# Placing edge records: SyncE writes part of the nodes' own records row by row, weight mixing moves into placing, and more tiles of the sums are fetched row by row

**Trace summary.** How to read it: one execution, slowest core, us unless ns; L and a number is a source line. 1 busy time by engine, 2 the same in 40 slices (tenths; PEclk the granted TensorE clock), 3 DMA queues, 4 the chain that set the end, 5 groups by cost and what they waited for, 6 DMA issues and landing times. The chain is left out here.

```text
span 9299.6 us, 188785 instructions
## 1 busy us (share of the span) xinstructions
PE 7208.0 (78%) x38181; PEld 4833.4 (52%) x38181; DVE 6019.4 (65%) x20923; ACT 3136.1 (34%) x10551; POOL 6545.5 (70%) x6930
## 2 busy tenths in 40 slices
PE   6555546888897788878788757777677777899999
PEld 4222224443443334433333346656566666799999
DVE  6666645444444444456665567777677777799888
ACT  2222210000020000000000045555466555699998
POOL 3777777777716777767777677777577777477776
PEclk5555557666696766569988877787777777899999
DMA  4222224222254222222222132222222222221121
GB/s 120 89 86 88 86 79 100 55 55 55 54 225 103 55 55 55 55 55 55 54 54 54 48 65 61 61 61 61 50 61 61 61 61 61 83 52 52 52 53 51
DMA packets 326947, 637.93 MB, mean 69 GB/s; under 512 B 148074, under 2 KB 196373, under 8 KB 314392
## 3 DMA queue, kind: packets, MB, share of 16 engines
q0 software_dynamic: 220800, 413.59, 18.4%
q1 hardware_dynamic: 96916, 215.41, 7.0%
q10 hardware_dynamic: 8484, 1.48, 0.1%
HBM read 479.04 MB, written 150.92 MB: 68 GB/s over the span
## 5 line engine op out<-in xcount | busy, mean ns | idle before, releaser
L1195 POOL DMA_INDIRECT relsum_rows<-relation_table,tab_idx x1950 | 1840.1, 944 | 825.1 <-issue 415.8
L1254 PE MATMUL relsum_sums<-relsum_hot,relsum_rows 128*128 128x128 f32 x3900 | 1322.7, 436 | 460.1 <-DMA relsum_rows<-relation_table,tab_idx 405.8
L1254 PEld LDWEIGHTS relsum_sums<-relsum_hot,relsum_rows 128*128 128x128 f32 x3900 | 890.5, 275 | 1449.6 <-DMA relsum_rows<-relation_table,tab_idx 1401.3
L1059 POOL DMA_INDIRECT conv_rows<-tensor_table,src_idx x997 | 942.8, 946 | 405.8 <-issue 220.6
L1195 POOL DMA_INDIRECT gcnsum_rows<-x_table,src_idx x985 | 933.4, 948 | 329.7 <-issue 193.0
L717 POOL DMA_INDIRECT records<-sort_recs,place_rows x968 | 926.8, 957 | 295.2 <-issue 295.2
L1059 POOL DMA_INDIRECT gat2sum_rows<-gat_table,src_idx x977 | 924.4, 946 | 297.9 <-issue 226.3
L1059 POOL DMA_INDIRECT gat1sum_rows<-gat_table,src_idx x977 | 924.1, 946 | 297.9 <-issue 221.7
L1257 PE MATMUL relsum_streamed<-relsum_wide 128*128 128x512 bf16 x1994 | 1108.7, 556 | 0.0
L1207 DVE TENSOR_SCALAR relsum_hot<-relsum_digits,dst_rel,w 128x128 f32<-128x128 f32 x1994 | 809.0, 406 | 421.5 <-issue 420.2
L2292 ACT ACTIVATE conv_rows_attr<-conv_rows,conv_rec 128x64 f32<-128x64 f32 x2991 | 755.3, 334 | 50.9 <-SPq L2251 40.7
(11 more groups left out here) (422 smaller groups left out, 16202.1 us busy)
## 6 DMA issues: line engine op xcount, KB each, us to landing
relation_table<-table_row SPq DMA_DIRECT2D x30, 2048.0 KB, 6.3
relsum_rows_SP<-relation_table SPq DMA_DIRECT2D x2816, 0.5 KB
relsum_rows_ACT<-relation_table ACTq DMA_DIRECT2D x2816, 0.5 KB
relation_table<-sort_space SPq DMA_DIRECT2D x40, 1024.0 KB
gat1sum_side_rows<-gat_table SPq DMA_DIRECT2D x2560, 0.6 KB
gat2sum_side_rows<-gat_table SPq DMA_DIRECT2D x2560, 0.6 KB
relsum_rows<-relation_table,tab_idx POOLq DMA_INDIRECT x1950
place_lo_wide<-lo_rows SPq DMA_DIRECT2D x121, 256.0 KB
```

The costliest lines, as they stand in the source:

```text
L1059: pool.indirect_dma_start(bufs[:, t % depth, :], None, table, bass.IndirectOffsetOnAxis(ap=idx[:, t:t + 1], axis=0)).then_inc(landed[t % l ...
L1195: pool.indirect_dma_start(rows[:, t % depth, :], None, table, bass.IndirectOffsetOnAxis(ap=idx[:, t:t + 1], axis=0)).then_inc(landed[t % d ...
L1254: pe.matmul(bank[:, 0:P], tile_rows, hot[:, t % HOTS, :], start=True, stop=True).then_inc(s["multiplied"], 1)
```

**Timings so far.**

- time, median of 3 runs: 9299.51 us (9297.32 to 9303.82)
- the profiled execution's own time: 9301.36 us
- its span: 9299.6 us
- busy PE / DVE / ACT / POOL: 7208.0 / 6019.4 / 3136.1 / 6545.5 us
- mean granted clock of TensorE: 0.746
- software DMA queue (q0): 220800 packets, 413.59 MB
- hardware DMA queue (q1): 96916 packets, 215.41 MB

**Reference program.**

```python
# layer 0, twice (with relu between): 32 relations mixed out of 8 bases
W = jnp.einsum('rb,bdf->rdf', coeff, basis)
Hr = jnp.einsum('nd,rdf->nrf', h, W)
msg = Hr[src, etype] * norm
agg = jax.ops.segment_sum(msg, dst, num_segments=N)
...
# layer 1
h = jnp.matmul(x, weight)
aggregated = jax.ops.segment_sum(h[src] * edge_weight[:, None], tgt, num_segments=num_nodes)
...
# layer 2: two attention layers over the edges and one loop per node
loop = jnp.arange(n, dtype=edge_index.dtype)
src = jnp.concatenate([edge_index[0], loop])
dst = jnp.concatenate([edge_index[1], loop])
...
# layer 3: a tensor product on the edges, summed by dst
...
x = _layernorm(x + layer(x, ...), axis=-1)    # after each layer
```

**Patch.** The mixing of the weights leaves `count_edges`: TensorE makes the 16 chunks in the first 8 batches of placing, ScalarE copies them out, SyncE stores them, and the table of layer 0 begins at batch 13 (before: batch 1). In placing, the eight products that count the edges taken before each tile are now made at once, with one copy by ScalarE for a batch in place of seven. SyncE writes 20 of the 30 blocks of the nodes' own records, 2560 records of 80 bytes, one a transfer, 32 at a time in two batches out of three; GpSimd writes the other 10. To do so, SyncE first sends a list of row numbers to memory and back. In the sums, every 50th tile in place of every 80th goes to a side engine: 30 tiles in place of 20 in the first relational sum, 36 in place of 24 in the second, 26 in place of 12 in the graph sum, where ScalarE is new.

```diff
@@ count_edges
             for b in range(batches):
                 pe.wait_ge(s["hot"], b + 1)
...
                 mm.then_inc(s["counted"], 1)
-                if 2 <= b < chunks + 2:
-                    mix(b - 2)
...
-            for c in range(chunks):
-                group, k = c // 2, c % 2
-                act.wait_ge(s["mixed"], c + 1)
...
-                act.copy(mixed[:, group % 2, k * cols:(k + 1) * cols], mix_ps[c % 4][:, :]).then_inc(s["mix_copied"], 1)
...
+            for i, piece in enumerate(pieces):
+                width = piece.stop - piece.start
+                act.wait_ge(s["attrs_loaded"], 6 * 16 * (i + 1))
+                act.copy(recs[:, piece, R_EA:R_EA + 4], ea_in[:, 0:width, :])
+                act.copy(recs[:, piece, R_LEN:R_LEN + LEN], len_in[:, 0:width, :]).then_inc(s["attrs_staged"], 1)
@@ place_edges, SyncE
+            def write_self(piece):
+                numbers = nc.values_load_multi_w_load_instructions(
+                    self_numbers[:, piece * at_once:(piece + 1) * at_once], engines=[ENGINES["SP"]], min_val=0,
...
+                for e in range(at_once):
+                    blk, lane = divmod(piece * at_once + e, P)
+                    sp.dma_start(records_bytes[:, bass.ds(numbers[e], 4 * REC)],
+                                 node_rec[lane:lane + 1, blk, :].bitcast(U8)).then_inc(self_landed[piece % 2], 16)
+
+            load_lo(0)
+            load_lo(1)
+            sp.wait_ge(self_side["listed"], 1)
+            sp.dma_start(self_listed.rearrange("n p -> p n"), self_bytes[:, :],
+                         allow_slow_non_contiguous=True).then_inc(self_side["list_out"], 16)
+            sp.wait_ge(self_side["list_out"], 16)
+            sp.dma_start(self_numbers[:, :], self_listed.rearrange("(o n) p -> o (n p)", o=1)).then_inc(self_side["list_in"], 16)
+            sp.wait_ge(self_side["list_in"], 16)
+            half, written = 0, 0
             for b in range(SBATCHES):
-                load_lo(b)
-                while half < halves and 4 * half + 4 <= max(0, (b - lo_bufs - made_at) * per_batch):
+                if b >= 2:
+                    load_lo(b)
+                if b % 3 and written < pieces:
+                    write_self(written)
+                    written += 1
+                if 0 <= b - 2 < groups:
+                    store_mixed(b - 2)
+                if b - 2 == groups:
+                    load_weights()
+                while half < halves and 4 * half + 4 <= made_before(b - lo_bufs):
                     store(half)
                     half += 1
@@ place_edges, TensorE
-                left = list(table_chunks(b))
+                left = list(outputs(b))
                 pe.wait_ge(s["hot"], b + 1)
+                for k in range(SB):
+                    mm = pe.matmul(taken[j][:, k:SB, 0:BLKS], hot_lo[:, j, k, :], over_rows(hot_hi[:, j, k, :], SB - k),
+                                   start=k == 0, stop=True, skip_group_check=True)
+                mm.then_inc(s["added"], 1)
                 for k in range(SB):
                     pe.matmul(own[j][:, k, 0:BLKS], earlier[:, j, k, :], hot_hi[:, j, k, :], start=k == 0, stop=True,
                               skip_group_check=True)
-                    if k:
-                        pe.wait_ge(s["taken_copied"], b * (SB - 1) + k)
-                        pe.matmul(own[j][:, k, 0:BLKS], hot_lo_t[:, j, k, :], taken_in[:, k % 2, :], start=False, stop=True,
-                                  skip_group_check=True)
-                    pe.matmul(taken[j][:, 0:BLKS], hot_lo[:, j, k, :], hot_hi[:, j, k, :], start=k == 0, stop=True,
-                              skip_group_check=True).then_inc(s["added"], 1)
-                    if left and k in (2, 5):
-                        make_table(left.pop(0))
+                if left:
+                    make(left.pop(0))
+                pe.wait_ge(s["taken_copied"], b + 1)
+                for k in range(1, SB):
+                    pe.matmul(own[j][:, k, 0:BLKS], hot_lo_t[:, j, k, :], taken_in[:, j, k - 1, :], start=False, stop=True,
+                              skip_group_check=True)
...
+                for n in left:
+                    make(n)
@@ place_edges, GpSimd
-            for b in range(BLKS):
+            for b in range(by_row, BLKS):
                 m = P if b < BLKS - 1 else LAST
                 pool.indirect_dma_start(records, bass.IndirectOffsetOnAxis(ap=node_row[0:m, b:b + 1], axis=0),
                                         node_rec[0:m, b, :], None).then_inc(s["self_written"], 16)
@@ RowByRow
-    STEP = 80
+    STEP = 50
@@ relational_layer
-                       aside=(("SP", 222, 10), ("ACT", 262, 10)))
+                       aside=(("SP", 204, 16), ("ACT", 229, 14)))
...
-                   aside=(("SP", 63, 12), ("ACT", 103, 12)))
+                   aside=(("SP", 73, 18), ("ACT", 98, 18)))
@@ gcn_layer
-                   banks=5, stream=256, aside=(("SP", 79, 12),))
+                   banks=5, stream=256, aside=(("SP", 89, 18), ("ACT", 614, 8)))
```

More of the change, by code:

```diff
@@ L68 @@
 HOTS = 6
+HALVES = 2
 BIG = 1e30
@@ L262, in sort_edges @@
             "space": sb("space", [P, D * D // 2], F32),
+            "coeff_t": sb("coeff_t", [HALVES * len(relation_layers) * BASES, P], F32),
         }
         lo_rows = nc.dram_tensor("lo_rows", (EC, P), F16, kind="Internal").ap()
-        count_edges(env, inp, dst, records, relation_layers, weights_dram, lo_rows, parts)
-        place_edges(env, records, lo_rows, table, parts)
+        count_edges(env, inp, dst, records, relation_layers, lo_rows, parts)
+        place_edges(env, records, lo_rows, weights_dram, table, parts)
 def one_hots(dve, to, values, digits):
@@ L273, in one_hots, with count_edges @@
     return dve.tensor_tensor(to, wide, digits.unsqueeze(1).to_broadcast(list(to.shape)), ALU.is_equal)
-def count_edges(env, inp, dst, records, layers, weights_dram, lo_rows, parts):
+def count_edges(env, inp, dst, records, layers, lo_rows, parts):
     nc = env.nc
-    recs, lo, hi, lo_f32, node_row, node_rec, base, space = parts.values()
+    recs, lo, hi, lo_f32, node_row, node_rec, base, space, coeff_t = parts.values()
     bufs = 2
@@ L288, in count_edges @@
     pieces = [slice(at, min(EC, at + span)) for at in range(0, EC, span)]
[L289 to L293, removed]
+    halves = HALVES
     mixers = halves * len(layers)
@@ L318, in count_edges @@
         pad_rec = sb("pad_rec", [P, TILES - (N + E) // P, REC], F32)
-        coeff_t = sb("coeff_t", [mixers * BASES, P], F32)
-        mixed = sb("mixed", [P, 2, 2 * cols], F32)
-        low_i, top_i = (mixed[:, k, 0:EC].bitcast(I32) for k in range(2))
+        low_i, top_i = (sb(f"digit_i{k}", [P, EC], I32)[:, :] for k in range(2))
         basis = space[0:mixers * BASES, :]
@@ L325, in count_edges @@
         sums = ps("sums", [P, 512], F32)
-        mix_ps = [ps(f"mix{j}", [P, cols], F32) for j in range(4)]
         s = {n: env.sig(f"count_{n}").sem for n in (
             "tails", "loaded", "mix_loaded", "split", "prepared", "lo_turned", "lo_copied", "lo_stored",
-            "above_made", "hot", "counted", "count1_ready", "summed", "attrs_loaded", "attrs_staged", "mixed",
-            "mix_copied", "weights_in", "node_recs", "pads_written")}
-        mix_stored = [env.sig(f"count_mix_stored{h}").sem for h in range(2)]
+            "above_made", "hot", "counted", "count1_ready", "summed", "attrs_loaded", "attrs_staged",
+            "node_recs", "pads_written")}
         block = ctx.enter_context(nc.Block(no_gpsimd_drain=True))
@@ L372, in _ @@
             sp.dma_start(rows[at0:at0 + 1, tile0, :], pad_rec[at0:at0 + 1, 0, :]).then_inc(s["pads_written"], 16)
[L373 to L386, removed]
+            for piece in range(1, len(pieces)):
+                sp.wait_ge(s["attrs_staged"], piece)
+                load_attrs(pieces[piece])
             sp.wait_ge(env.sig("x_loaded").sem, 32)
             sp.wait_ge(s["lo_stored"], 16)
-            sp.wait_ge(s["weights_in"], 16)
+            sp.wait_ge(s["mix_loaded"], 32 * mixers)
             sp.wait_ge(s["pads_written"], 48)
@@ L438, in _ @@
         def _(pe):
[L439 to L445, removed]
             for b in range(batches):
@@ L479, in _ @@
             act.copy(lo_t[:, :, :].rearrange("r j e -> r (j e)"), turn_ps[0:SBATCHES, :]).then_inc(s["lo_copied"], 1)
-            for c in range(chunks):
-                group, k = c // 2, c % 2
-                act.wait_ge(s["mixed"], c + 1)
-                if group >= 2 and k == 0:
-                    act.wait_ge(mix_stored[group % 2], 16 * halves * (group // 2))
-                act.copy(mixed[:, group % 2, k * cols:(k + 1) * cols], mix_ps[c % 4][:, :]).then_inc(s["mix_copied"], 1)
[L486 to L496, removed]
+            act.wait_ge(s["loaded"], 4 * 3 * 16)
+            act.copy(recs[:, :, R_SRC], ints["src"][:, :])
+            act.copy(recs[:, :, R_W], floats["w"][:, :])
```

(112 more changed lines are left out.)

**Predicted.** TensorE was taken to pace counting and GpSimd's issue of indirect transfers to pace elsewhere. Gains of 25 (counting), 45 (sums) and 2 us (placing) sum to 72 us: 9227 us, range 9190 to 9268.

**Outcome.** About level: a run takes 0.42% less time than it did.

| | before | after |
|---|---|---|
| time, median (lowest to highest) | 9301.27 us (9297.32 to 9304.26, 8 runs) | 9262.69 us (9256.60 to 9267.14, 8 runs) |
| ratio, 95% interval | | 0.9958 (0.9947 to 0.9969) |
| span of the profiled execution | 9299.6 us | 9269.1 us |
| busy PE / DVE / ACT / POOL | 7208.0 / 6019.4 / 3136.1 / 6545.5 us | 6874.9 / 6013.3 / 3044.0 / 6494.1 us |

A forecast was written before the change was run, and what follows sets the result against it.

The forecast's parts named there:

- Counting, forecast 25 us less: In counting, moving the mixing matmuls off TensorE frees up to 29 us; 25 us taken, as attribute loads may end later.
- Sums, forecast 45 us less: In the two relational sums and the graph sum, 36 more tiles leave GpSimd at 1.25 us each: 45 us.
- Placing, forecast 2 us less: In placing, GpSimd has 20 blocks less, 25 us, but idles some 24 us early: net gain about 2 us.
- 24 us of waiting: In placing's first 14 batches, GpSimd idles some 24 us while SyncE waits for its list and writes 32 rows.
- 27.6 us of SyncE per three batches: In placing after the first 14 batches, SyncE needs 27.6 us per three batches against GpSimd's 30.3.
- The rival named beforehand: In placing, SyncE paces through dearer or queued row writes; at 0.50 us a row about 9375 us; slower given 0.08.
- its second form: In placing, SyncE's row writes queue behind the table stores, so SyncE sets the pace; slower given 0.08.
- The bound of 0.47: In placing, the cost per row written, 0.47 us or more instead of 0.40, named for SyncE to set the pace.

**Why the prediction was right in its sum's direction and wrong in placing.**

The main cause of the gain is that GpSimd, which paces the three sums, issues 36 indirect gathers fewer, at 1.25 us each; that change alone took the kernel from 9304.2 to 9258.1 us. The gain of counting, 24 us, is more than eaten by placing, 34.5 us longer, because SyncE's 2560 single-record writes leave it no time to load the edges' digits, from which GpSimd's row numbers are made, when they are needed. With those writes given back to GpSimd, and all else as in the change, the kernel took 9229.5 us.

- **Counting, forecast 25 us less.** Right: placing began 24.4 us earlier. VectorE's last batches came every 3.01 us, where the mixing matmuls had made it 4.78 us. Counting's one-hots and matmuls ended 28 us earlier (118.98 us before, 90.95 us after, by the start of the copy of the counts), and the copies of the last attributes, done at 99.46 us, took the rest, for which the forecast had left room.
- **Sums, forecast 45 us less.** Right: the three stages became 12.3, 14.8 and 16.8 us shorter, 43.9 us for 36 tiles, 1.22 us a tile. A side tile, 128 rows that SyncE fetches one by one, kept its price of about 51 us, 0.40 us a row: 59.8 us from one to the next (48 gathers at 1.245 us) less 9.3 us of waiting.
- **Placing, forecast 2 us less.** Wrong: 34.5 us more. The 20 blocks of the nodes' own records did leave GpSimd (25.2 us), but its waits for row numbers came to 66.8 us, 58.7 us more than the issue gaps that would stand in their place (27 x 0.3).
  - At the start 24 us of waiting were forecast; seven waits by 258 us held 35.3 us, 33 us above issue. The kind of cause was the right one: the list of row numbers, sent to memory and back, kept SyncE for 15.5 us, the first 32 writes ended at 130.9 us, and only then were the digits of batch 2 loaded; GpSimd stood 14.11 us for them. With 10 blocks by SyncE, a shorter list and one piece in three batches, the waits fell to 1.1 us in all.
  - Afterwards none was forecast, from 27.6 us of SyncE per three batches; it was 31.35 us, against 30.3 us of GpSimd, and 25.5 us of waiting above issue came of that 1 us. The mis-sized term is the table store. Beside two pieces of 12.8 us the 27.6 left 2.0 us, no more than the issue of the digit loads and the stores, some 0.4 us each; but 32 records after a store of 1 MB began 4.36 us behind the transfer before them, and 2.21 us without one. Two pieces took 28.9 us in place of 25.6. Issuing the stores from ScalarE did not free SyncE of it (14.43 us for gap and piece with a store, 12.51 without), yet took the round to 29.47 us, below GpSimd's 30.3, and the kernel to 9237.6 us.

The rival named beforehand, that a row costs SyncE 0.47 us or more or queues behind the table stores, so that SyncE paces placing, is what happened, in its second form and mildly: (2.2 + 10.5) / 32 is 0.40 us a row undisturbed, and 14.46 / 32 = 0.45 us with the stores between. The bound of 0.47 was set too high: with the 2.0 us of other issue in the forecast's own 27.6, SyncE paces from (30.3 - 2.0) / 64 = 0.44 us a row, and 0.45 was enough.

The time stayed in the forecast range, 5 us from its upper end, because the miss in placing, 36.5 us, was about half of the gains; nothing in the prediction limited it to that, so this is in part luck: 25 + 45 + 2 were forecast; 24.4 + 43.9 less 34.5 less 3.3 elsewhere are the 30.5 us between the two profiled executions, and the medians lie 38.6 us apart.

The Trainium skill, DMA: Bandwidth & Descriptors, section Issuing engines are not separate DMA queues, says that transfers started by the scalar, sync or gpsimd engine run on the same 16 DMA engines and interleave, and that starting them from several engines saves only the sequencer's time for starting them. The trace agrees that they interleave: stores issued by ScalarE still stretched SyncE's 32 records, register load included, from 12.51 to 14.43 us. The move saved more than the time for starting them, though: a round of three batches became 1.9 us shorter, where 1.7 stores at 0.41 us are 0.7 us.

What stays open: why a store delays the single rows. The delay falls into the 3 us in which the store's packets run (single writes of 0.52 us in place of 0.23) and not into the time between its issue and its first packet, but no run shows what the two contend for. Nor did any run separate the parts of the list, the first writes and the stores of the mixed weights in the first 258 us.

**What to carry to other kernels.**

Work handed from the engine that sets the pace to an idle one must be budgeted against all else that one issues: here 64 rows and their register loads filled 25.4 of the 30.3 us that GpSimd takes for three batches, and what was left did not cover three small loads and the stores. Take the price of a small transfer from a stretch with the same big transfers around it. Putting loads that others wait for ahead of long runs of single transfers is the remedy that suggests itself; no run tried it. Moving half as much was better than moving all: 9222 us with 10 blocks against 9263 with 20.

**What the runs showed of the hardware.**

A single-row transfer with its address in a register costs SyncE about 0.32 us to issue (10.26 us for 32), and the register loads of 32 numbers 2.2 us, for writes of 80 bytes as for fetches of 512 (12.7 and about 12.8 us for 32). A store of 1 MB, whose own issue shows as 0.4 us, holds up SyncE's single-row transfers near it by about 2 us, from its own queue (4.36 against 2.21 us of gap) or from ScalarE's (14.43 against 12.51 us for gap and 32 rows). The register load of 32 numbers, 2.05 us at the least, took up to 5.01 us so. A list turned element by element, [128, 20] numbers of 4 bytes, was waited for 15.5 us; one of [128, 10] 10.1 and 11.9 us, and one of [128, 16] 10.5 us, so the wait does not go by the number of elements alone.
